# A graph kernel on one core: the last chunk of two layers' sorted sums in a loop of its own, and a bf16 part written by VectorE directly

## The chip, the cores and the metric

One core of a Trainium2 chip runs the kernel. The metric is device microseconds for one execution. The kernel before takes 13364.23 us, the median of three runs (13362.56 to 13365.14).

## What is computed

A graph of 12500 nodes and 400000 edges passes through three message passes. The edges are sorted by `dst`; the first two passes read a node row at `dst` and sum at `src`. The core of the reference, cut to what matters:

```
w = relu(edge_attr @ fc0_w1 + fc0_b1) @ fc0_w2 + fc0_b2      # per edge: 16x16 and 16x4 weights
x = node_attr[dst]
msg_s = einsum('ei,eij->ej', x, wa) * inv
msg_v = einsum('ei,eij,ec->ejc', x, wb, sh1) * inv
out = segment_sum(msg, src, N) / max(count(src), 1)           # then batch norm
w = relu(edge_attr @ fc1_w1 + fc1_b1) @ fc1_w2 + fc1_b2      # the second pass, from the first one's nodes
msg = (einsum('ei,eij->ej', s, wa) + einsum('eic,ec,eij->ej', v, sh1, wb)...) 
node1 = segment_sum(msg, src, N) / count                      # batch norm, residual, layer norm
```

A third pass (relation types, summed at `dst`) and a layer norm follow; the change does not touch them.

## The kernel before

**Groups and turns.** 640 edges (5 tiles of 128) are a group. A turn is U = 5 groups, so there are 625 groups and TURNS = 125 turns. Each engine has its own instruction stream, written by `pipelined`: a list of pairs (lag, step). In loop position `it * 5 + u` the step with lag L works on the group L positions back. Within one position the order of the list is the order on the engine. Positions whose set of active steps stays the same for at least three turns become a hardware loop; the rest is written out.

**The two convolution passes** (layer 0 and layer 1, `conv_pass`). In the main part of each group TensorE makes the edge weights in `ps_w` (`weights_first`, `weights_second`), VectorE multiplies them with the rows (`prod`), reduces to `msg`, and the float32 message is split into three bf16 parts that go into `payload`: `high` (ScalarE copies msg to bf16), `without_high` (VectorE, `rest = msg - high`), `middle` (ScalarE), `without_middle` (VectorE, `low_rest = rest - middle`) and `low` (ScalarE casts `low_rest` to bf16 and signals `payload_ready`). GpSimd then scatters the payload's 640 rows to their sorted places in DRAM, five indirect DMAs to a group (`scatter`).

**The sorted sums.** The 125 turns are CHUNKS = 5 chunks of CT = 25 turns. Once a chunk is scattered, its rows are read back in sorted order and summed per source node, with 7 reads of 640 rows ("entries") to a turn: group u of a turn takes 2, 1, 2, 1, 1 of them (`TAKEN`). For an entry, SyncE fetches `got` (`load_sorted`, which waits until TensorE has used up the same slot one turn before), ScalarE makes `code`, `far` and one of five selection matrices `which` (`relative`, `measure`, `find_which`), VectorE makes the other four (`find_which`), TensorE runs ten matmuls into a PSUM bank (`sum_block`), and VectorE adds the bank into the table `sums` (`add_block`). All of these steps have lags of OFFSET * U + 3 and more, with OFFSET = CT + 3 = 28: they run 28 turns behind the main part, and for the first 97 turns beside it. After the main part has ended, 28 turns of sums remain, still in the same `pipelined` call.

**The bank of the sums.** `banks` and `free_since` say which bank `sum_block` writes and how many groups back `add_block` must have emptied it. Layer 0 has room for one `ps_block` bank, and each sum waits for the add of the group before it. Layer 1 has two. On VectorE the add has lag after + 6; `find_which` has lag after + 4 in layer 0 and after + 3 in layer 1, so between the selection matrices of a group and its add one other group's matrices stand in layer 0, and two in layer 1.

Of the kernel before, what the change touches and what calls it, by code (L numbers as in the profile page):

```python
# [23 lines left out]
ALU = mybir.AluOpType  # L24
# [3 lines left out]
P = 128  # L28
# [3 lines left out]
G = 5  # L32
# [32 lines left out]
OFFSET = CT + 3  # L65
SR, SC = 125, E // 125
# [13 lines left out]
main_over = [False]  # L80


def pipelined(eng, steps, turns=TURNS, over=None):

    def turn_of(it, state):
        for u in range(U):
            for (lag, step), active in zip(steps, state):
                turn, slot = it + (u - lag) // U, (u - lag) % U  # L90
                if isinstance(turn, int) and not 0 <= turn < turns:
                    continue
                if active:
                    step(turn, slot)

    def state_of(it):
        first, last = zip(*((it + (0 - lag) // U, it + (U - 1 - lag) // U) for lag, _ in steps))
        if any(f < 1 <= l + 1 or f < turns <= l for f, l in zip(first, last)):
            return None
        if over and turns <= it < over:  # L100
            return None
        return tuple(0 <= f < turns for f in first)

    it, end = 0, turns + max((lag + U - 1) // U for lag, _ in steps)
    while it < end:
        main_over[0] = it >= turns
        state, stop = state_of(it), it + 1
        while stop < end and state is not None and state_of(stop) == state:
            stop += 1
        if state is None or stop - it < 3:  # L110
            for one in range(it, stop):
                turn_of(one, [True] * len(steps))
        else:
            with eng.Fori(it, stop) as turn:
                turn_of(turn, state)
        it = stop


def build(nc, x, eaT, he, ev, indices, dst_cols, dst_first, meta, w1, b1, w2, bn0, bn1, ws, wa, basis, comp, out):
    ctx = ExitStack()  # L120
    with ctx:
# [479 lines left out]
        def pass_semaphores(layer, st):  # L601
# [7 lines left out]
            low_rest_ready = named("low_rest_ready", (0, 1))  # L609
# [31 lines left out]
            return (scattered, ways_in, high_ready, rest_ready, middle_ready, low_rest_ready, payload_ready, member_ready,  # L641
# [4 lines left out]
        def edge_pass(layer, windowed, semaphores, table_rows=None):  # L646
# [3 lines left out]
            (_, _, _, _, _, _, _, _, _, _, dst_back, in_ready, rows_ready, hidden_out, added, preset, hid_mm, hid_ready, w_done, mult_done,  # L650
# [417 lines left out]
        def conv_pass(layer, semaphores, bucket_sems, sums):  # L1068
# [3 lines left out]
            (scattered, ways_in, high_ready, rest_ready, middle_ready, low_rest_ready, payload_ready, member_ready,  # L1072
# [19 lines left out]
            with ExitStack() as st:  # L1092
# [5 lines left out]
                low_rest = sb(name("low_rest"), [P, max(RING) + 1, G, nf], on=st)  # L1098
# [27 lines left out]
                def _(sp):  # L1126
# [32 lines left out]
                    def load_sorted(turn, u):  # L1159
                        batch = turn * U + u  # L1160
                        if u == 0:
                            if isinstance(turn, int):
                                for k in range(U):
                                    need(sp, scattered[k], 16 * G * min(turn + CT, TURNS))
                                    sp.sem_inc(passed)
                            elif not main_over[0]:
                                for k in range(U):
                                    need(sp, scattered[k], 16 * G * (turn + CT))
                                    sp.sem_inc(passed)
                        need(sp, block_sums, batch - U + 1)  # L1170
                        sp.sem_inc(passed)
                        for v in TAKEN[u]:
                            row = sp.value_load(entry_row[0:1, bass.ds(turn * V + v, 1)], min_val=0, max_val=E - GE)
                            sp.dma_start(got[:, v].rearrange("p g f -> p (g f)"),
                                         table[bass.ds(row, GE), :].rearrange("(p g) f -> p (g f)", p=P)).then_inc(sorted_in[v], 16)
                    need(sp, preset, presets)
                    pipelined(sp, [(0, load)] + ([(3, load_ways), (4, store_hidden)] if layer == 0 else [])
                              + [(OFFSET * U + 4, load_sorted)],
                              over=OFFSET + TURNS - CT + 1)
# [26 lines left out]
                def _(pe):  # L1206
# [71 lines left out]
                    def sum_block(turn, u):  # L1278
                        batch = turn * U + u
                        need(pe, block_added, batch - free_since[u])  # L1280
                        for v in TAKEN[u]:
# [4 lines left out]
                            for h in range(2):  # L1286
                                at = ((v - TAKEN[u][0]) * 2 + h) * ncols
                                for g in range(G):
                                    mm = nc.tensor.matmul(ps_block[:, banks[u], at:at + ncols], which[:, v, g, h * P:(h + 1) * P],  # L1289
                                                          got_parts[:, v, g, 0:ncols], start=g == 0, stop=g == G - 1)  # L1290
                        mm.then_inc(block_sums, 1)
                    if layer == 0:
                        pipelined(pe, [(1, weights_first), (0, hidden_first), (0, read_window), (1, weights_second), (0, hidden_second),
                                       (1, rank), (OFFSET * U + 5, sum_block)])
                    else:
                        pipelined(pe, [(0, read_window), (1, weights_first), (1, weights_second), (OFFSET * U + 5, sum_block)])

                @block.scalar
                def _(act):
# [46 lines left out]
                    def low(turn, u):  # L1346
                        n = turn * U + u
                        need(act, low_rest_ready, n + 1)
                        nc.scalar.activation(parts[:, u, :, 2 * nf:3 * nf], low_rest[:, RING[u]], ACT.Copy).then_inc(payload_ready, 1)

# [34 lines left out]
                    if layer == 0:  # L1385
                        pipelined(act, [(6, low), (5, high), (0, find_reads), (1, relu_first), (1, take_rows), (after + 3, relative),
                                        (5, address), (after + 3, measure), (1, relu_second), (5, middle), (after + 4, find_which)])
                    else:
                        pipelined(act, [(7, low), (5, middle), (4, high), (0, find_reads), (0, take_rows), (after + 3, relative), (4, address),
                                        (after + 3, measure), (after + 4, find_which)])  # L1390

                @block.vector
                def _(dve):
# [71 lines left out]
                    def without_middle(turn, u):  # L1465
                        n = turn * U + u
                        need(dve, middle_ready, n + 1)
                        need(dve, payload_ready, n - 1)
                        nc.vector.tensor_tensor(low_rest[:, RING[u]], rest[:, RING[u]], parts[:, u, :, nf:2 * nf],
                                                ALU.subtract).then_inc(low_rest_ready, 1)  # L1470
# [24 lines left out]
                    def add_block(turn, u):  # L1495
                        need(dve, block_sums, turn * U + u + 1)
                        for v in TAKEN[u]:
# [4 lines left out]
                            ins = nc.vector.tensor_tensor(part, ps_block[:, banks[u], at:at + 2 * ncols].rearrange("p (h f) -> p h f", h=2),  # L1502
# [4 lines left out]
                    if layer == 0:  # L1507
                        pipelined(dve, [(after + 6, add_block), (3, vectors), (1, multiply_first), (4, without_middle), (after + 4, find_which),
                                        (1, multiply_second), (0, find_member), (1, place), (3, without_high), (2, reduce)])
                    else:  # L1510
                        pipelined(dve, [(after + 6, add_block), (0, along_products), (4, without_middle), (0, along_sums), (1, reduce),
                                        (0, multiply_first), (after + 3, find_which), (2, without_high), (0, multiply_second)])
# [286 lines left out]
```

## Time and profile before

| what | us |
|---|---|
| median of three runs | 13364.23 |
| the profiled execution | 13358.99 |
| its span in the profile | 13357.1 |
| VectorE busy | 10800.3 (81%) |
| GpSimd busy | 9048.4 (68%) |
| TensorE matmul busy | 9529.8 (71%) |
| ScalarE busy | 7405.4 (55%) |

Layer 0's edge pass runs from about 340 to 4921 us of the span, layer 1's from about 5000 to 9295 us, and layer 2's after that. In the part after the main loops (4493 to 4921, and about 8970 to 9295) only the sorted sums run. A wait is read as "who stood idle <- whose end released it"; "issue" is idle time for which the profile shows no releaser.

### The profile page before, as it was taken

The page shows a single profiled execution, that of the slowest core. Times are in us where ns is not written, and L with a number is a line of the kernel's source. Part 1 is how long each engine was busy: PE and PEld are TensorE (multiplying, and loading weights), DVE is VectorE, ACT ScalarE, POOL GpSimd, SP SyncE. Part 2 cuts the span into 40 slices and gives each one's busy share as a digit, 9 for nine tenths or more (in the row PEclk, how much of TensorE's full clock was granted, in tenths as well). Part 3 has the DMA queues.
Part 4 walks back from the last instruction along what each step waited for, and adds up shares of the span by engine and source line. Part 5 has one row for each costly group of instructions (what it writes and reads, how often), then busy time and mean ns, then how long its engine had stood idle before and what let it go on. Part 6 is the DMA issues. An engine that isn't in the chain of part 4 may idle for free. (4 is left out here: it accounts for less than half of the span.)

```text
span 13357.1 us, 333458 instructions
## 1 busy us (share of the span) xinstructions
PE 9529.8 (71%) x70993; PEld 5667.3 (42%) x70994; DVE 10800.3 (81%) x24073; ACT 7405.4 (55%) x20881; POOL 9048.4 (68%) x9389
## 2 busy tenths in 40 slices
PE   2888888888888526667777776762777777777776
PEld 2545555555555424444444444442233333333332
DVE  7788999999999757678888888886677777777776
ACT  0666777777777634446666666665333333333332
POOL 0677777777777307777777777770777777777775
PEclk8999999999999758888888888885888888888887
DMA  1333444444444213334343333331222222222221
GB/s 72 91 87 96 109 107 108 108 108 108 108 108 108 74 56 64 61 67 76 75 76 75 76 75 76 75 66 40 41 40 41 40 40 40 40 40 40 40 40 30
DMA packets 1487783, 942.28 MB, mean 71 GB/s; under 512 B 780995, under 2 KB 1395115, under 8 KB 1486267
## 3 DMA queue, kind: packets, MB, share of 16 engines
q1 hardware_dynamic: 1187672, 796.44, 26.2%
q0 software_dynamic: 300000, 144.60, 6.2%
q8 instruction: 41, 0.67, 0.0%
q14 instruction: 70, 0.57, 0.0%
HBM read 729.67 MB, written 210.18 MB: 70 GB/s over the span
## 5 line engine op out<-in xcount | busy, mean ns | idle before, releaser
L767 POOL DMA_INDIRECT rows_2w<-x_tab,idx_2w x3125 | 2955.9, 946 | 1321.3 <-issue 952.0
L1197 POOL DMA_INDIRECT sorted<-payload_0w,dest_0w x3125 | 3054.3, 977 | 1123.3 <-issue 1022.1
L1197 POOL DMA_INDIRECT sorted<-payload_1w,dest_1w x3125 | 3015.0, 965 | 991.5 <-issue 903.6
L816 PE MATMUL ps_w_2w<-rel_parts,onehot_2w 128*128 128x272 bf16 x9375 | 1917.3, 322 | 1004.8 <-DVE prod_2w L1011 936.5
L1242 PE MATMUL ps_w_1w<-w_sb,hid_1w 128*128 128x320 f32 x6250 | 2335.5, 531 | 30.6 <-DVE prod_1w L1430 29.5
L1242 PE MATMUL ps_w_0w<-w_sb,hid_0w 128*128 128x320 f32 x6250 | 2012.4, 453 | 339.9 <-DVE prod_0w L1430 277.6
L877 ACT ACTIVATE in_window_2w<-distance_2w,ones 128x640 f32<-128x640 f32 x625 | 517.4, 828 | 2323.8 <-PE ps_sum_2w L832 2323.7
L1242 PEld LDWEIGHTS ps_w_1w<-w_sb,hid_1w 128*128 128x128 f32 x6250 | 1390.2, 233 | 641.6 <-issue 314.0
L816 PEld LDWEIGHTS ps_w_2w<-rel_parts,onehot_2w 128*128 128x128 bf16 x9375 | 724.0, 105 | 1899.9 <-DVE prod_2w L1011 1082.7
L1011 DVE TENSOR_TENSOR prod_2w<-ps_w_2w,rows_2w 128x544 f32<-128x544 f32 x1250 | 1030.9, 862 | 588.1 <-DMA rows_2w<-x_tab,idx_2w 575.6
L832 PE MATMUL ps_sum_2w<-in_window_2w,msg_2w 128*32 128x128 f32 x6250 | 1433.1, 316 | 4.9 <-DVE msg_2w L1047 4.9
L1430 DVE TENSOR_TENSOR prod_1w<-ps_w_1w,rows_1w 128x640 f32<-128x640 f32 x1250 | 1230.1, 984 | 250.8 <-PE ps_w_1w L1242 246.2
L1242 PEld LDWEIGHTS ps_w_0w<-w_sb,hid_0w 128*128 128x128 f32 x6250 | 1089.7, 190 | 753.4 <-DVE prod_0w L1430 438.5
L1430 DVE TENSOR_TENSOR prod_0w<-ps_w_0w,rows_0w 128x640 f32<-128x640 f32 x1250 | 1232.4, 986 | 28.7 <-PE ps_w_0w L1242 19.1
L1447 DVE TENSOR_REDUCE msg_1w<-prod_1w 128x80 f32<-128x1600 f32 x625 | 1135.0, 1816 | 7.3 <-issue 0.3
L1447 DVE TENSOR_REDUCE msg_0w<-prod_0w 128x100 f32<-128x1600 f32 x625 | 1130.8, 1809 | 0.0
L872 ACT ACTIVATE distance_2w<-places,from_first_2w 128x128 f32<-128x128 f32 x3125 | 981.2, 389 | 110.9 <-DVEq L930 30.0
L1229 PE MATMUL ps_in_1w<-window_1w,reads_1w 128*128 128x32 bf16 x9375 | 341.3, 179 | 977.6 <-ACT reads_1w L1309 960.5
L1028 DVE TENSOR_REDUCE msg_2w<-prod_2w 128x85 f32<-128x1360 f32 x625 | 974.6, 1559 | 0.0
L1213 PE MATMUL ps_in_0w<-feat_0w,w_sb 128*96 128x320 f32 x2500 | 887.3, 437 | 109.2 <-ACT rows_0w L1332 95.7
L1289 PE MATMUL ps_block_0w<-got_0w,which_0w 128*128 128x85 bf16 x8750 | 502.3, 219 | 503.6 <-DVEq L1505 498.8
L1319 ACT ACTIVATE hid_0w<-ps_in_0w,b_sb 96x320 f32<-96x320 f32 x1250 | 651.1, 521 | 376.3 <-PE ps_in_0w L1213 306.0
(305 smaller groups left out, 15202.7 us busy)
## 6 DMA issues: line engine op xcount, KB each, us to landing
got_0w<-sorted SPq DMA_DIRECT2D x875, 120.0 KB
targets_0w<-short SPq DMA_DIRECT2D x625, 160.0 KB
targets_1w<-short SPq DMA_DIRECT2D x625, 160.0 KB
types_2w<-short SPq DMA_DIRECT2D x625, 160.0 KB
feat_0w<-eaT SPq DMA_DIRECT2D x625, 120.0 KB
hidden<-hid_0w SPq DMA_DIRECT2D x625, 120.0 KB
hid_1w<-hidden SPq DMA_DIRECT2D x625, 120.0 KB
got_1w<-sorted SPq DMA_DIRECT2D x875, 65.0 KB
```

Of the source, the lines that this page charges most:

```text
L767: nc.gpsimd.indirect_dma_start(out=rows[:, u, g, :], out_offset=None, in_=table, in_offset=bass.IndirectOffsetOnAxis(ap=idx[:, u, frm, g:g ...
L816: mm = nc.tensor.matmul(ps_w[:, g, 0:wcols], onehot[:, u, g * P:(g + 1) * P], rel_parts[:, k, :], start=k == 0, stop=k == 2)
L832: mm = nc.tensor.matmul(ps_sum[0:fw, u % 3, 0:P], msg[:, u, g, start:start + fw], in_window[:, u, g, :], start=g == 0, stop=g == G - 1)
L872: ins = nc.scalar.activation(distance[:, g * P:(g + 1) * P], places[:], ACT.Abs, bias=from_first[:, bass.ds(n * G + g, 1)], scale=-1.0)
L1011: nc.vector.tensor_tensor(prod[:, RING[u], g0:g1, :].rearrange("p g (j i) -> p g j i", i=ni), ps_w[:, g0:g1, 0:wcols].rearrange("p g (j i) ...
L1028: nc.vector.reduce_sum(msg[:, u, :, 0:nj], prod[:, RING[u]].rearrange("p g (j i) -> p g j i", i=ni), AX.X).then_inc(msg_ready if layer == ...
L1197: nc.gpsimd.indirect_dma_start(out=table, out_offset=bass.IndirectOffsetOnAxis(ap=dest[:, u, g:g + 1], axis=0), in_=payload[:, u, g, :], i ...
L1213: nc.tensor.matmul(ps_in[0:DH, 0:GE // 2], w1_sb[:], feat[:, u, c * (GE // 2):(c + 1) * (GE // 2)], start=True, stop=True).then_inc(hid_mm, 1)
L1242: mm = nc.tensor.matmul(ps_w[:, g, 0:W], hid[:, u, g * P:(g + 1) * P], w2_sb[:, layer, :], start=True, stop=True)
L1319: nc.scalar.activation(hid[0:DH, u, c * (GE // 2):(c + 1) * (GE // 2)], ps_in[0:DH, 0:GE // 2], ACT.Relu, bias=b1_sb[:]).then_inc(hid_read ...
L1430: nc.vector.tensor_tensor(prod[:, RING[u], g0:g1, :].rearrange("p g (j i) -> p g j i", i=ni), ps_w[:, g0:g1, 0:W].rearrange("p g (j i) -> ...
L1447: nc.vector.reduce_sum(msg[:, u, :, 0:nj], prod[:, RING[u]].rearrange("p g (j i) -> p g j i", i=ni), AX.X).then_inc(msg_ready if layer == ...
```

## The change

1. `pipelined` takes `first`, and a step may carry an end turn of its own as third member. The sorted-sum steps of layers 0 and 1 end in the shared call at turn BESIDE = TURNS - CT = 100.
2. A second `pipelined(..., first=BESIDE)` on each engine does turns 100 to 124 of the sums. There the sums go to `ps_w[:, u]` (five banks, free after the last multiply) and wait only for the add of five groups back. On VectorE the order is `find_which` (lag 0), add (lag 2); on ScalarE `find_which` (1), `relative` (0), `measure` (0). SyncE waits once for all scatters ahead of it.
3. `low`, `low_rest` and their semaphore are gone: `without_middle` writes the payload's low part as bf16 and signals `payload_ready`; it no longer waits for `payload_ready` of two groups back.

```
-def pipelined(eng, steps, turns=TURNS, over=None):
+def pipelined(eng, steps, first=0, turns=TURNS):
...
                     pipelined(sp, [(0, load)] + ([(3, load_ways), (4, store_hidden)] if layer == 0 else [])
-                              + [(OFFSET * U + 4, load_sorted)],
-                              over=OFFSET + TURNS - CT + 1)
+                              + [(OFFSET * U + 4, load_sorted, BESIDE)])
+                    for k in range(U):
+                        sp.wait_ge(scattered[k], 16 * G * TURNS)
+                    pipelined(sp, [(0, load_late)], first=BESIDE)
...
+                    def sum_late(turn, u):
+                        need(pe, block_added, turn * U + u - U + 1)
+                        sum_into(ps_w[:, u], turn, u)
...
+                    pe.wait_ge(mult_done, 2 * NG)
+                    pipelined(pe, [(0, sum_late)], first=BESIDE)
...
-                    def low(turn, u):
-                        n = turn * U + u
-                        need(act, low_rest_ready, n + 1)
-                        nc.scalar.activation(parts[:, u, :, 2 * nf:3 * nf], low_rest[:, RING[u]], ACT.Copy).then_inc(payload_ready, 1)
...
+                    pipelined(act, [(1, find_which), (0, relative), (0, measure)], first=BESIDE)
...
                         need(dve, middle_ready, n + 1)
-                        need(dve, payload_ready, n - 1)
-                        nc.vector.tensor_tensor(low_rest[:, RING[u]], rest[:, RING[u]], parts[:, u, :, nf:2 * nf],
-                                                ALU.subtract).then_inc(low_rest_ready, 1)
+                        nc.vector.tensor_tensor(parts[:, u, :, 2 * nf:3 * nf], rest[:, RING[u]], parts[:, u, :, nf:2 * nf],
+                                                ALU.subtract).then_inc(payload_ready, 1)
...
-                        pipelined(dve, [(after + 6, add_block), (3, vectors), (1, multiply_first), (4, without_middle), (after + 4, find_which),
+                        pipelined(dve, [(after + 6, add_block, BESIDE), (3, vectors), (1, multiply_first), (4, without_middle), (after + 4, find_which, BESIDE),
...
+                    pipelined(dve, [(0, find_which), (2, add_late)], first=BESIDE)
```

**VectorE, layer 0, the loop over the last sums.** The rows are the engine's program in order; `which_0w` are selection matrices (x4 is one entry), `sums_0w` the add of one entry, TENSOR_LOAD the read of its column into a register. Before, the head of that loop (the add of a one-entry group, then the matrices of the one-entry group two positions on):

```order
L114 UNCONDITIONAL_BRANCH
L114 ISA
L1499 ISA
L1499 TENSOR_LOAD entry_col
L1499 ISA x2
L1502 ISA
L1502 TENSOR_TENSOR sums_0w<-ps_block_0w,sums_0w 128x2x85
L77 REGISTER_ALU
L77 ISA x2
L1492 TENSOR_SCALAR which_0w<-span,code_0w 128x256 x4
```

In the changed kernel, the head of the new loop:

```order
L111 UNCONDITIONAL_BRANCH
L111 ISA
L78 ISA
L1490 TENSOR_SCALAR which_0w<-span,code_0w 128x256 x4
L78 REGISTER_ALU
L1490 TENSOR_SCALAR which_0w<-span,code_0w 128x256 x4
L78 ISA
L1503 ISA
L1503 TENSOR_LOAD entry_col
L1503 ISA x2
L1506 ISA
L1506 TENSOR_TENSOR sums_0w<-ps_w_0w,sums_0w 128x2x85
```

The matrices of a group now come first and the add behind them; that add is of the group two back (lags 0 and 2) and reads `ps_w`. Before, the add followed the matrices of the group one on (lags +6 and +4).

**ScalarE, layer 0, main loop.** Before, around the cast of the low part:

```order
L1344 ACTIVATE payload_0w<-rest_0w 128x5x28
L77 ISA
L1381 ACTIVATE which_0w<-far_0w,ones 128x256
L1349 ACTIVATE payload_0w<-low_rest_0w 128x5x28
L77 REGISTER_ALU
L1339 ACTIVATE payload_0w<-msg_0w 128x5x28
```

In the changed kernel:

```order
L1347 ACTIVATE payload_0w<-rest_0w 128x5x28
L78 ISA
L1379 ACTIVATE which_0w<-far_0w,ones 128x256
L78 REGISTER_ALU
L1342 ACTIVATE payload_0w<-msg_0w 128x5x28
```

One instruction to a group has gone, and with it the place where ScalarE stands until VectorE has made `low_rest`.

## Rows read from the trace of the kernel before

**Rows 1.** Stretches: length, busy PE, PEld, DVE, ACT, POOL (count), clock, DMA share, GB/s.
```profile
2000.00:4400.00 2400.00, 2014.02 (x16614) 1358.24 (x16613) 2283.08 (x5349) 1886.66 (x5417) 1750.07 (x1782) 1.00 0.42 108
4550.00:4900.00 350.00, 134.21 (x1618) 114.77 (x1615) 190.57 (x805) 184.87 (x485) 0.00 (x0) 0.50 0.21 57
6500.00:8900.00 2400.00, 1696.65 (x14726) 1165.16 (x14727) 2137.65 (x5286) 1534.95 (x4611) 1824.21 (x1889) 0.86 0.39 75
9000.00:9280.00 280.00, 83.35 (x1700) 73.25 (x1700) 184.90 (x846) 185.35 (x505) 0.00 (x0) 0.50 0.17 40
```

**Rows 2.** Stretches for sums_0w, then sums_1w, alone: DVE busy (adds, one per entry).
```profile
4550.00:4900.00 350.00, 53.97 (x161) 0.50 0.21 57
...
9000.00:9280.00 280.00, 43.51 (x170) 0.50 0.17 40
```

**Rows 3.** VectorE's waits, 4550:4900, then 9000:9280: us in total, times, longest.
```profile
DVE sums_0w L1502 <- PE ps_block_0w L1289: 95.7, 69, 1.7
DVE sums_0w L1502 <- DVE sums_0w L1502: 24.0, 46, 0.5
DVE which_0w L1492 <- DVE sums_0w L1502: 20.8, 70, 0.3
DVE which_0w L1492 <- ACT code_0w L1368: 14.7, 45, 0.3
...
DVE which_1w L1492 <- DVE sums_1w L1502: 31.3, 102, 0.3
DVE sums_1w L1502 <- DVE sums_1w L1502: 29.3, 49, 0.6
DVE sums_1w L1502 <- issue: 28.5, 97, 0.6
DVE which_1w L1492 <- ACT code_1w L1368: 6.2, 19, 0.3
```

**Rows 4.** Timeline, layer 0's last sums: start us, us, instruction, [idle before <- releaser].
```profile
4700.84 1.59 PE L1289 MATMUL ps_block_0w<-got_0w,which_0w 128*128 128x85 bf16 x20 [1.51 <-DVEq L1505]
...
4703.31 0.34 DVE L1502 TENSOR_TENSOR sums_0w<-ps_block_0w,sums_0w 128x170 f32 x1 [1.57 <-PE ps_block_0w L1289]
4704.15 0.34 DVE L1502 TENSOR_TENSOR sums_0w<-ps_block_0w,sums_0w 128x170 f32 x1 [0.51 <-DVE sums_0w L1502]
...
4704.78 0.88 PE L1289 MATMUL ps_block_0w<-got_0w,which_0w 128*128 128x85 bf16 x10 [2.35 <-DVEq L1505]
```

**Rows 5.** Timeline, SyncE's fetches and ScalarE's first use of two of them.
```profile
4703.36 0.34 SPq L1174 DMA_DIRECT2D got_0w<-sorted  x1
...
4704.53 0.34 SPq L1174 DMA_DIRECT2D got_0w<-sorted  x1
...
4706.71 0.30 ACT L1368 ACTIVATE code_0w<-got_0w,entry_code 128x5 f32<-128x5 f32 x1 [0.87 <-DMA got_0w<-sorted]
4707.21 1.66 DVE L1492 TENSOR_SCALAR which_0w<-span,code_0w 128x256 bf16<-128x256 bf16 x8 [0.34 <-ACT code_0w L1368]
```

**Rows 6.** VectorE's wait at the very end of layer 0's sums (timeline).
```profile
4921.17 0.34 DVE L1502 TENSOR_TENSOR sums_0w<-ps_block_0w,sums_0w 128x170 f32 x1 [1.96 <-PE ps_block_0w L1289]
```

**Rows 7.** Waits of VectorE, 2000:4400, and of GpSimd, 6500:8900.
```profile
DVE msg_0w L1454 <- DVE sums_0w L1502: 73.8, 287, 0.3
...
POOL sorted L1197 <- issue: 541.9, 1777, 0.3
```

**Rows 8.** Timeline, layer 1's first low part and first scatter.
```profile
5024.62 0.24 DVE L1469 TENSOR_TENSOR low_rest_1w<-rest_1w,payload_1w 128x80 f32<-128x80 f32 x1
...
5028.46 0.96 POOL L1197 DMA_INDIRECT sorted<-payload_1w,dest_1w  x1 [38.82 <-ACT payload_1w L1349]
```

**Rows 9.** Groups by form: count, busy us, mean ns, idle before us and releasers.
```profile
L1349 ACT ACTIVATE payload_0w<-low_rest_0w 128x140 bf16<-128x140 f32 x625 | 199.8, 320 | 429.0 <-DVE low_rest_0w L1469 426.7 <-issue 2.3
L1469 DVE TENSOR_TENSOR low_rest_0w<-rest_0w,payload_0w 128x140 f32<-128x140 f32 x625 | 195.4, 313 | 83.8 <-ACT payload_0w L1344 83.0 <-DVE sums_0w L1502 0.2
L1462 DVE TENSOR_TENSOR rest_0w<-msg_0w,payload_0w 128x140 f32<-128x140 f32 x625 | 183.5, 294 | 69.3 <-ACT payload_0w L1339 68.9
```

## What the change is expected to do

> **What bounds the kernel now.** I read the stretches first, because busy shares over the whole span mix stages with different limits, and then asked in each stage who waits for whom.
>
> In layer 0's main part with sums beside it VectorE is busy 2283.08 of 2400 us, 95% [rows 1]. Most of the rest is a wait on itself: 73.8 us before `msg_0w`, for the add ahead of it [rows 7]. Nothing there waits for ScalarE (79% busy), so VectorE sets this stage.
>
> In layer 1's main part VectorE has 11% to spare, and GpSimd issues 1889 scatters in 2400 us, one every 1.27 us [rows 1]. Its gaps are the same 0.3 us before each, with no releaser [rows 7]: five scatters are 6.35 us, and that is the pace of a group. GpSimd sets this stage; what ScalarE or VectorE save in it turns into waiting.
>
> After the main parts only sums are left, and no engine is full. Layer 0 does 161 entries in 350 us, 2.174 us each; layer 1 does 170 in 280 us, 1.647 us each [rows 2]. In both, VectorE and ScalarE are busy about 55 to 66%, TensorE less [rows 1]. The reader is to see in [rows 3] that the idle time differs in kind. In layer 0 VectorE waits 95.7 us for TensorE's bank; in layer 1 it waits only for its own adds, for issue, and a little for `code`. [rows 4] show the ring in layer 0: TensorE fills the one bank, VectorE starts the add as soon as TensorE is done, and TensorE starts the next sum 2.35 us after its last because VectorE must first have emptied the bank. In layer 1 VectorE is the pace: it is never idle for another engine but for 6.2 us.
>
> **The change, part by part.**
>
> *Layer 0, turns 100 to 124, 175 entries.* Five banks take away the ring, and the lags 0 and 2 put two groups of matrices between a group's own and its add, which is the order of layer 1's last sums. So I price the new loop as layer 0's own VectorE work with layer 1's gaps. Own work: 190.57 / 161 = 1.184 us an entry [rows 1, 2]. Gaps: (280 - 184.90) / 170 = 0.559 us an entry, from the same rows. Together 1.743 us, 12.2 us a turn against 15.2 now. Saved: (2.174 - 1.743) x 175 = **75.4 us**. Both ends: with no gaps at all it would be (2.174 - 1.184) x 175 = 173 us; if the waits for TensorE stay, 0. I take the layer 1 gaps, because the instructions and their order are the same and only the operand widths differ.
>
> Is another engine then late? ScalarE's work is 184.87 / 161 = 1.15 us an entry, 8.0 us a turn; TensorE has 134.21 / 161 = 0.83 us an entry at the clock of 0.50 (its 1.2 GHz level) that the stretch shows [rows 1, 2]. Both fit into 12.2.
>
> *Turns 97 to 99* stay in the shared call, in one bank, at the old 15.2 us: no gain.
>
> *Layer 1, turns 100 to 124.* It already has the order and nothing of another engine to wait for. I cost it at nothing. If the wait for `code` went too, 6.2 / 170 x 175 = 6 us; if its gaps vanished, 98 us (0.559 x 175).
>
> *The seam.* VectorE now drains turn 99 before it starts turn 100. The last add of a drain waited 1.96 us for TensorE [rows 6]. Once more in each layer: **4 us lost**. Fetches of turn 100 are not held longer than now, since the old code also waits for all scatters before them, and SyncE needs only the slot of turn 99 to be free.
>
> *`low` goes.* ScalarE loses 625 instructions of 320 ns in layer 0, and a stall of 427 us before them [rows 9], and as many in layer 1. In layer 0 that is hidden: VectorE is the bound and does not wait for what ScalarE would now do sooner. In layer 1 it is hidden behind GpSimd. If those covers were gone the 320 ns would be worth up to 200 us. What is late next is what was late before. One place is not covered: GpSimd in layer 1 stands until its first payload. VectorE has the first low part at 5024.62 + 0.24, and the first scatter starts at 5028.46 [rows 8]; with some 0.3 us for the signal it can start 3.3 us earlier, and a stage paced by GpSimd keeps that: **3 us gained**.
>
> *The subtraction that writes bf16* is not in the trace. Nearest are the same subtraction with a float32 result, 313 ns, and the one before it, 294 ns, which has the same strided bf16 operand [rows 9]. Losing one wait may bring the 313 to 294: 625 x 0.019 = 12 us gained in layer 0, where VectorE is full. A dearer write would lose as directly: 0.1 us more each is 63 us. I take no difference.
>
> **Sum:** 75 + 3 - 4 = 74 us. The profiled execution took 13358.99 us (span 13357.1), 5 us under the median of 13364.23; it would come to 13285, the median to **13290 us**, 0.55% faster. What a measurement of this kernel tells from no change is about 0.2%, 27 us.
>
> **The rivals.**
>
> *A. VectorE's gaps vanish with the ring.* The next add depends on the last only through semaphores; if the late loop has work queued, the gaps might close. Layer 0 would then save 173 us and layer 1 98 us: 13364 + 4 - 3 - 271 = 13094; layer 0 alone, 13192. Against it: layer 1 has two banks and matrices queued, and still idles 0.56 us an entry [rows 3], and 0.51 us lie between two adds of one bank [rows 4]. The Trainium skill, page "VectorE: DVE Perf Modes", section "The DRAIN you can't avoid", says that the semaphore between chained Vector operations costs nothing extra. By that rule the 0.51 us would not be there; this trace disagrees, and the sum goes by the trace.
>
> *B. The fetch becomes the new ring.* A slot of `got` is fetched again only after its sum. For a two-entry group: sum ends 4702.43, second fetch issued 4704.53, `code` begins 4706.71, matrices 4707.21 to 4708.87 [rows 4, 5], then 1.6 us of sums: about 8.1 us around, under 12.2. The landing is 2.18 us; it would have to grow by 4 us to bind, and by 7 us to eat all of the gain. Layer 0's main part moves 108 GB/s where this loop wants some 71 (57 x 15.2 / 12.2) [rows 1]. If this or ScalarE's chain holds the loop at 14.5 us a turn, only 18 us are saved: 13347. The Trainium skill, page "DMA: Bandwidth & Descriptors", section "Anatomy of one DMA — SWDGE (gpsimd) path", puts about 2.0 us of fixed cost on a DMA, most of it the write receipt; by it a fetch cannot get faster either, and an estimate for 120 KB is 2.3 us.
>
> *C. Slower: a half-word write costs VectorE more.* The place is the subtraction in layer 0's main part, where VectorE is 95% busy. If the 140 bf16 elements took two more passes, 0.29 us each, 625 of them are 184 us: 13290 + 184 = 13474. It cancels the gain from 0.12 us on and makes the kernel measurably slower from 0.16 us. Against it: ScalarE writes the same 140 bf16 elements from float32 in 320 ns [rows 9], and VectorE's 1.66 us for eight bf16 `which` of 256 elements [rows 5] are 0.21 us each; neither row hints at such a cost.
>
> *D. The loop does not do what it says.* If VectorE's wait for TensorE in layer 0 came from late `which` matrices and not from the bank, five banks would change nothing: 13365. Against it: TensorE's own wait is put down to VectorE's signal of an emptied bank (L1505) [rows 4].
>
> **How the numbers follow.** Forecast, with 25 us either way for the gaps, the seam and the 313 ns: 0.74. A: 0.08. B: 0.07. C: 0.04. D: 0.03. The rest, 0.04, is a main part that gains some tens of us. The range reaches from 13240 (gaps shrink by a third, or the subtraction also gains) to 13325 (half of the gain held back by B). Faster by over 0.2%: forecast, A, the rest and a part of B, 0.90. Within 0.2%: most of B, D, a weak C, 0.07. Slower: 0.03.
>
> **What the profile after would show.** Layer 0's late loop at 12.2 us a turn with VectorE's waits for `ps_w_0w` under 10 us in all; right if its idle time reads like layer 1's, wrong if it names PE or `code`. Layer 1's late loop unchanged at 11.5 us a turn. VectorE's subtraction at 290 to 315 ns. Layer 0's main part still 6.7 us a group, layer 1's 6.35 us, first scatter 3 us earlier. ScalarE's busy time down by layer 0's 200 us and what layer 1's casts take, with no gain of its own. The prediction is wrong if a main part changes its pace, or the late loop's gaps are not layer 1's.

## The result, and the profile after

The changed kernel takes 13220.17 us (median of 4 runs, 13217.40 to 13223.43), the kernel before 13364.57 us (4 runs, 13362.56 to 13365.14): a ratio of 0.9892, 95% interval 0.9875 to 0.9909. It gained 144 us where 74 were forecast, and lies 20 us below the range. The profiled execution took 13219.7 us, span 13217.9.

Five instants cut the span into pieces: the start of the last message reduction of layer 0, in each layer the first add that combines the sums, and layer 1's first and last scatter.

| piece, us | before | after | gained | forecast |
|---|---|---|---|---|
| layer 0, to its last message | 4486.4 | 4465.7 | 20.7 | 0 |
| layer 0, last message to combining add | 435.3 | 335.6 | 99.7 | 71 |
| to layer 1's first scatter | 106.8 | 103.0 | 3.8 | 3 |
| layer 1, first to last scatter | 3966.8 | 3970.0 | -3.2 | 0 |
| layer 1, last scatter to combining add | 300.3 | 281.3 | 19.0 | -2 |
| after that | 4061.6 | 4062.3 | -0.7 | 0 |

These are the last four of the five instants, from the timeline after.

```profile
4801.26 3.02 DVE L1520 TENSOR_TENSOR sums_0w<-sums_0w 128x2744 f32<-128x2744 f32 x1
...
4904.28 0.96 POOL L1192 DMA_INDIRECT sorted<-payload_1w,dest_1w  x1 [34.56 <-DVE payload_1w L1467]
...
8874.30 0.96 POOL L1192 DMA_INDIRECT sorted<-payload_1w,dest_1w  x1 [0.30 <-issue]
...
9155.61 1.79 DVE L1520 TENSOR_TENSOR sums_1w<-sums_1w 128x1568 f32<-128x1568 f32 x1
```

The stretches after, read against [rows 1]: layer 0's main part, then the late loops (columns: length, busy PE, PEld, DVE, ACT, POOL with counts, clock, DMA share, GB/s).

```profile
2000.00:4400.00 2400.00, 2026.41 (x16728) 1365.57 (x16727) 2288.54 (x5388) 1791.69 (x5098) 1731.96 (x1796) 1.00 0.42 108
4550.00:4790.00 240.00, 126.50 (x1494) 105.44 (x1492) 172.58 (x746) 169.11 (x450) 0.00 (x0) 0.50 0.29 77
8900.00:9140.00 240.00, 85.76 (x1539) 69.71 (x1535) 165.38 (x767) 175.19 (x466) 0.00 (x0) 0.50 0.18 43
```

The adds of sums_0w and sums_1w alone in those two loops, against [rows 2]:

```profile
4550.00:4790.00 240.00, 49.85 (x150) 0.50 0.29 77
...
8900.00:9140.00 240.00, 39.22 (x154) 0.50 0.18 43
```

Layer 0's late loop takes 240 / 150 = 1.60 us an entry (2.174 before, forecast 1.743), layer 1's 240 / 154 = 1.558 (1.647 before). VectorE's work in layer 0 is 172.58 / 150 = 1.150 us an entry and its gaps are 0.45; the forecast had 1.184 and 0.559.

VectorE's waits in the two late loops, against [rows 3] (us in total, times, longest):

```profile
DVE which_0w L1490 <- DVE sums_0w L1506: 18.2, 63, 0.3
DVE which_0w L1490 <- ACT code_0w L1366: 16.3, 22, 0.7
DVE sums_0w L1506 <- DVE sums_0w L1506: 15.6, 43, 0.5
DVE sums_0w L1506 <- issue: 10.9, 64, 0.2
DVE which_0w L1490 <- PE ps_w_0w L1290: 6.5, 21, 0.3
...
DVE sums_1w L1506 <- DVE sums_1w L1506: 22.0, 44, 0.6
DVE which_1w L1490 <- DVE sums_1w L1506: 18.5, 65, 0.3
DVE which_1w L1490 <- ACT code_1w L1366: 16.4, 23, 0.8
DVE sums_1w L1506 <- issue: 11.0, 66, 0.2
```

No add waits for TensorE any more. What matters more stands in layer 1, where VectorE's work and its order are what they were. One turn there had these gaps on VectorE in the timeline, first in the kernel before, then in the changed one:

```profile
9054.91 0.26 DVE L1502 TENSOR_TENSOR sums_1w<-ps_block_1w,sums_1w 128x96 f32 x1 [0.62 <-issue]
...
9057.44 0.26 DVE L1502 TENSOR_TENSOR sums_1w<-ps_block_1w,sums_1w 128x96 f32 x1 [0.27 <-issue]
9058.30 0.26 DVE L1502 TENSOR_TENSOR sums_1w<-ps_block_1w,sums_1w 128x96 f32 x1 [0.60 <-DVE sums_1w L1502]
```

```profile
9055.11 1.66 DVE L1490 TENSOR_SCALAR which_1w<-span,code_1w 128x256 bf16<-128x256 bf16 x8 [0.73 <-ACT code_1w L1366]
...
9060.42 0.25 DVE L1506 TENSOR_TENSOR sums_1w<-ps_w_1w,sums_1w 128x96 f32 x1
9061.09 0.26 DVE L1506 TENSOR_TENSOR sums_1w<-ps_w_1w,sums_1w 128x96 f32 x1 [0.41 <-DVE sums_1w L1506]
```

The 0.62 us has only moved: it is the place where the loop goes round, and after the change it stands as 0.73 us before the first matrices of a turn. The saving is in the two adds that follow a long run of matrices: their gaps were 0.27 and 0.60 us and are none and 0.41, 0.46 us less in a turn. The waits of TensorE in the same stretches say why; this is layer 1 before, then after:

```profile
PE ps_block_1w L1289 <- DVEq L1505: 197.4, 97, 3.8
```

```profile
PE ps_w_1w L1290 <- DVE which_1w L1490: 140.7, 146, 2.3
PE ps_w_1w L1290 <- ACT which_1w L1379: 13.4, 7, 2.3
```

Before, 97 of TensorE's waits in layer 1 ended with VectorE's signal of an emptied bank. It was the ring of [rows 4] again, with two banks: the late sum showed on VectorE as the 0.27 us called "issue". I had not read TensorE's waits there, since VectorE's named only itself.

In layer 0's main part the two subtractions after, against [rows 9], in 2000:4400 (count, busy us, mean ns, idle before):

```profile
L1461 DVE TENSOR_TENSOR rest_0w<-msg_0w,payload_0w 128x140 f32<-128x140 f32 x359 | 106.5, 297 | 0.0
L1467 DVE TENSOR_TENSOR payload_0w<-rest_0w,payload_0w 128x140 bf16<-128x140 f32 x359 | 105.6, 294 | 0.0
```

### The profile page after: what moved, and what is told of

Read it like the earlier page. It is cut to its first block and busy times, and to the rows that moved or that the text cites. A ratio compares the mean times of both kernels' runs of the same rounds, so it can differ in the third digit from the quotient of the medians.

```text
span 13217.9 us, 330447 instructions
## 1 busy us (share of the span) xinstructions
PE 9562.3 (72%) x70993; PEld 5676.1 (43%) x70994; DVE 10773.4 (82%) x24073; ACT 7124.7 (54%) x19631; POOL 9016.9 (68%) x9389
## 5 line engine op out<-in xcount | busy, mean ns | idle before, releaser
L1192 POOL DMA_INDIRECT sorted<-payload_0w,dest_0w x3125 | 3018.9, 966 | 1138.0 <-issue 1002.6
L828 PEld LDWEIGHTS ps_sum_2w<-in_window_2w,msg_2w 128*32 128x32 f32 x6250 | 466.6, 116 | 889.3 <-issue 883.7
```

The costliest lines, as they stand in the source:

```text
L828: mm = nc.tensor.matmul(ps_sum[0:fw, u % 3, 0:P], msg[:, u, g, start:start + fw], in_window[:, u, g, :], start=g == 0, stop=g == G - 1)
L1192: nc.gpsimd.indirect_dma_start(out=table, out_offset=bass.IndirectOffsetOnAxis(ap=dest[:, u, g:g + 1], axis=0), in_=payload[:, u, g, :], i ...
```

## The experiments

Each kernel ran beside the kernel before on its own chip, and these chips differ by up to 18 us (13362 to 13380), so a kernel is read by its difference to that. The last three columns are the pieces of its profiled execution, as in the table above: layer 0 to the last message, its tail, layer 1's tail.

| kernel | us | before, same chip | ratio (95%) | to message | tail 0 | tail 1 |
|---|---|---|---|---|---|---|
| changed kernel | 13220.2 | 13364.6 | 0.9892 | 4465.7 | 335.6 | 281.3 |
| loop_only | 13238.6 | 13361.6 | 0.9909 (0.9892-0.9925) | 4488.1 | 331.9 | 276.1 |
| low_only | 13341.6 | 13361.6 | 0.9985 (0.9976-0.9995) | 4466.4 | 435.4 | 298.9 |
| late_one_bank | 13337.7 | 13361.6 | 0.9982 (0.9973-0.9992) | 4468.1 | 439.5 | 294.3 |
| late_two_banks | 13279.2 | 13378.6 | 0.9926 (0.9910-0.9943) | 4468.3 | 366.8 | 294.3 |
| late_lag1 | 13256.8 | 13367.1 | 0.9918 (0.9901-0.9934) | 4464.0 | 358.3 | 291.4 |
| late_act_order | 13219.7 | 13361.6 | 0.9894 (0.9878-0.9911) | 4464.3 | 335.7 | 281.5 |
| late_unrolled | 13160.0 | 13367.1 | 0.9844 (0.9827-0.9860) | 4465.5 | 303.4 | 245.7 |
| late_from_97 | 13216.8 | 13380.0 | 0.9879 (0.9863-0.9896) | 4465.1 | 322.0 | 276.3 |
| unrolled_from_97 | 13159.1 | 13380.0 | 0.9836 (0.9819-0.9852) | 4466.1 | 289.3 | 246.0 |
| all_unrolled_97 | 13158.4 | 13380.0 | 0.9836 (0.9820-0.9853) | 4466.7 | 289.5 | 246.8 |
| main_unrolled | 13114.8 | 13380.0 | 0.9803 (0.9787-0.9819) | 4424.1 | 289.2 | 246.2 |
| extra_wait | 13231.0 | 13367.1 | 0.9898 (0.9881-0.9915) | 4476.6 | 331.9 | 276.1 |
| wait_on_act | 13246.0 | 13378.6 | 0.9902 (0.9885-0.9919) | 4479.7 | 332.2 | 275.9 |
| f32_target | 13226.0 | 13367.1 | 0.9894 (0.9878-0.9911) | 4464.3 | 335.6 | 281.3 |
| spare_cast | 13239.7 | 13378.6 | 0.9897 (0.9880-0.9913) | 4468.0 | 335.3 | 281.4 |

Kernels with the same main part agree there within 4 us (4464.0 to 4468.3). Two stretches that no edit touches vary by more than ten: that of layer 1's scatters runs from 3966.8 to 3978.5 us, and the one behind layer 1's tail from 4061.6 to 4074.6. A profiled execution lies up to 18 us from its kernel's median (late_one_bank 13356.1 against 13337.7). So below some 10 us the pieces are better evidence than the total.

**loop_only and low_only: the two parts apart.**

```diff
+ def low(turn, u): ... nc.scalar.activation(parts[..low..], low_rest[:, RING[u]], ACT.Copy)   # loop_only
+ need(dve, payload_ready, n - 1); nc.vector.tensor_tensor(low_rest[:, RING[u]], ...)
```

> The late loop alone: ScalarE casts the low part again from a float32 tile, and the subtraction waits for that cast. Theory 1 (two separate gains: the loop is worth the 99.7 us of layer 0's tail and the 19.0 us of layer 1's, the subtraction the 20.7 us of layer 0's main part): 13364.6 - 119 = 13246 us, the last message of layer 0 at 4486 us as before, the loops at 1.58 and 1.54 us an entry, the subtraction at 313 ns. Rival 1 (layer 0's main part gains from how the program's loops are now cut, and not from the subtraction): 13225 us, last message at 4466 us.

> The other part alone: the kernel before, with the subtraction that writes bf16 into the payload and no cast or wait behind it. Theory 1: 13364.6 - 20.7 - 3.8 = 13340 us; last message of layer 0 at 4466 us, tails at 435 and 300 us as before. Rival 1 (the subtraction is worth nothing, as it was forecast): 13361 us, last message at 4486 us. A third possibility, that without the cast ScalarE also makes the tails shorter, cannot be, since no cast is in them; it would show as a time below 13335 us.

The loop alone gains 123 us (119 expected), the subtraction alone 20 (24 expected); together they make the 144. The main part follows the subtraction (4466.4 against 4488.1), the tails follow the loop, but for 4 and 5 us that loop_only's tails are shorter than the changed kernel's; the last section has what differs there.

**late_one_bank, late_two_banks: the banks.**

```diff
- need(pe, block_added, turn * U + u - U + 1); sum_into(ps_w[:, u], turn, u)
+ need(pe, block_added, turn * U + u - free_since[u]); sum_into(ps_block[:, banks[u]], turn, u)   # one
+ need(pe, block_added, turn * U + u - (0, 2, 1, 1, 1)[u]); sum_into(ps_w[:, (0, 1, 0, 1, 0)[u]], turn, u)   # two
```

> The changed kernel, but the late loop's sums go into the banks of before (one in layer 0, two in layer 1), with their waits; loop, lags and ScalarE's order stay. Theory 1 (the banks are the gain of both loops): layer 0 back to about 15.2 us a turn (2.17 us an entry), layer 1 to 11.5 us (1.647), together some 104 + 19 = 123 us: 13343 us. Rival 2 (the order of the three engines' work in the loop of its own is the gain, the banks only allow it): 13225 us, loops at 1.58 and 1.54 us an entry. My forecast, which gave layer 1 nothing for its banks, needs layer 1 at 1.54 here.

> The changed kernel with layer 1's two banks and its waits in the late loop of both layers. Theory 7 (the forecast took layer 1's gaps as VectorE's own, but part of them was the wait for two banks): layer 0's late loop comes out near the forecast's 1.743 us an entry (against 1.58 with five banks), 25 to 28 us more, and layer 1's loses its 13 us: 13255 to 13261 us. Rival 7 (two banks are as good as five in layer 0, the forecast's gaps were wrong for another reason): 13233 us, layer 0 at 1.60.

With the banks of before, layer 0's tail is 439.5 us, 4 more than before: without banks the late loop gains nothing, its turns take 15.40 us against 15.18. Layer 1's tail is 294.3 us: 13 of its 19 us come from the banks. The other 6 come from turns 97 to 99: once the shared call ends at turn 100, their steps fall into no hardware loop and stand written out. The adds that end turns 96 and 99 in layer 1, before, then after:

```profile
8973.75 0.26 DVE L1502 TENSOR_TENSOR sums_1w<-ps_block_1w,sums_1w 128x96 f32 x1 [0.31 <-issue]
...
9008.58 0.26 DVE L1502 TENSOR_TENSOR sums_1w<-ps_block_1w,sums_1w 128x96 f32 x1 [0.62 <-issue]
```

```profile
8851.59 0.26 DVE L1506 TENSOR_TENSOR sums_1w<-ps_block_1w,sums_1w 128x96 f32 x1
...
8880.98 0.26 DVE L1506 TENSOR_TENSOR sums_1w<-ps_block_1w,sums_1w 128x96 f32 x1 [0.89 <-DVE sums_1w L1506]
```

The three turns take 29.4 us instead of 34.8, in late_one_bank as well; in layer 0, held by its one bank, they take 44.3 instead of 45.6. The late loop with two banks runs at 11.51 us a turn in layer 1, as before (11.56).

Two banks in layer 0 decide the question. The tail is 366.8 us, 68.5 less than before, where I had forecast 71; five banks take another 31.2 us off (25 to 28 expected). The stretch of late_two_banks, its waits of VectorE and of TensorE:

```profile
4560.00:4780.00 220.00, 100.02 (x1241) 88.30 (x1242) 143.37 (x613) 137.36 (x365) 0.00 (x0) 0.50 0.25 68
...
DVE sums_0w L1506 <- DVE sums_0w L1506: 18.0, 35, 0.5
DVE which_0w L1490 <- DVE sums_0w L1506: 16.6, 53, 0.3
DVE sums_0w L1506 <- PE ps_w_0w L1290: 16.1, 18, 0.9
...
PE ps_w_0w L1290 <- DVEq L1509: 120.8, 53, 3.6
```

It does 123 entries in 220 us, 1.789 us each, of which 16.1 us are adds that wait for TensorE. TensorE's 53 waits are for an emptied bank, as in layer 1 before. Its time is close to the 1.743 us that I had forecast, in part by luck, for the forecast had under 10 us of such waits; the changed kernel has another loop. The Trainium skill, page "Perfetto Trace Analysis", section "Matmuls", says that independent groups of matmuls should rotate through PSUM banks so that emptying one overlaps the next group; the step from two banks to five, 31 us, agrees.

**late_lag1, late_act_order: the order inside the late loop.**

```diff
- pipelined(dve, [(0, find_which), (2, add_late)], first=BESIDE)
+ pipelined(dve, [(0, find_which), (1, add_late)], first=BESIDE)                    # late_lag1
- pipelined(act, [(1, find_which), (0, relative), (0, measure)], first=BESIDE)
+ pipelined(act, [(0, relative), (0, measure), (1, find_which)], first=BESIDE)      # late_act_order
```

> The changed kernel with one group of matrices, not two, between a group's matrices and its add (the distance that layer 0 had). It separates the banks from the distance. Theory 1 (banks alone): a sum takes TensorE 0.9 to 1.7 us behind the matrices, and the next group's matrices take VectorE 0.9 to 1.7 us, so an add would wait up to 1 us where a short group follows a long one: 0.2 to 0.5 us an entry, 13290 to 13390 us. Rival 2 (the distance does not matter once there are five banks): 13220 us.

> The changed kernel with ScalarE's order in the late loop as before: code and distance of a group first, then the matrix of the group before. Theory 3 (this order gives nothing, ScalarE has time to spare): 13220 us, loops at 1.58 and 1.54 us an entry. Rival 3 (the order made TensorE's matrices early and is part of the gain): both loops 0.05 to 0.1 us an entry slower, 13238 to 13255 us, and TensorE's waits name ScalarE's matrix instead of VectorE's.

One group of matrices between matrices and add costs 22.7 us in layer 0 and 10.1 in layer 1: the distance matters, but less than the banks, and less than I expected from the lengths of the groups (34 us over the changed kernel's own difference, where 70 to 170 were expected). ScalarE's order is worth nothing.

**late_unrolled, late_from_97, unrolled_from_97, all_unrolled_97, main_unrolled: VectorE's gaps.**

```diff
+ if flat or state is None or stop - it < 3:      # every turn written out instead of eng.Fori
+ pipelined(dve, [(0, find_which), (2, add_late)], first=BESIDE, flat=True)
+ BESIDE = TURNS - OFFSET                         # the four other kernels: late turns 97 to 124
+ pipelined(sp, [(0, load_sorted)], first=BESIDE, turns=TURNS - CT)   # the same four, ahead of the wait for all scatters
```

> The changed kernel with VectorE's late calls written out instead of looped (the other engines keep their loops). In the loop VectorE idles 0.45 us an entry in layer 0, and each turn has one gap of 0.74 us where the loop goes round, against 0.31 elsewhere; the unrolled turns 97 to 99 show 0.22 and 0.42 us where the loop has 0.31 and 0.51. Theory 4 (VectorE's own register work and the loop's turn-round set these gaps): about 0.5 us for the turn-round and 4 x 0.09 + 2 x 0.1 us for the rest, 1 us a turn less: 50 us over both layers, 13170 us. Rival 4 (the gaps are the signals between dependent instructions and the wait for code): 13220 us, with the same gaps.

> The changed kernel with turns 97 to 99 in the late calls too: the shared calls end with the last message, and 28 turns have five banks. Theory 1 (the one bank costs the three turns of layer 0 some 3.6 us each, 14.6 against 11.0): 13220 - 11 = 13209 us. Rival 6 (the work of the drained turns is hidden beside the last messages, or the seam moves and costs as much): 13220 us or above.

> Both of what helped or should help: turns 97 to 124 in VectorE's late calls, written out. Theory 4 with theory 1: 13160 - 11 - 3 turns x 2 layers x 1 us = 13143 us. If the unrolled loop is already held by ScalarE (busy 160.6 of 200 us in it) or by fetches, only the bank's part shows or none: 13150 to 13160 us.

> As the one before, with TensorE's and ScalarE's late calls written out too. If VectorE alone sets the pace: the same time as that one within 3 us, 13143 us. If ScalarE's or TensorE's loops give late matrices or codes, whose waits take a part of VectorE's remaining 0.27 us of idle time an entry: up to 10 us less.

> As the one with turns 97 to 124 written out on VectorE, and VectorE's main calls of layer 0 written out as well. In that part VectorE is 95% busy and idles 0.25 us a group before the small product (74 us of 2400 behind an add). Theory 4 (the register work of the loop is the cause, 0.1 to 0.2 us a group, and the turn-round 0.4 us a turn): 60 to 160 us less than the 13143 us, 12985 to 13085 us. Rival 4 (the signals between the instructions are the cause): 13143 us.

Written out, VectorE's late calls save 32.2 us in layer 0 and 35.6 in layer 1, more than the 25 that I expected of each. First a turn of the changed kernel's loop in layer 0 (VectorE, and of ScalarE the code of the last row's first entry), then the same calls written out:

```profile
4613.46 0.33 DVE L1506 TENSOR_TENSOR sums_0w<-ps_w_0w,sums_0w 128x170 f32 x1
4613.60 0.30 ACT L1366 ACTIVATE code_0w<-got_0w,entry_code 128x5 f32<-128x5 f32 x1 [1.47 <-DVE which_0w L1490]
4614.00 0.34 DVE L1506 TENSOR_TENSOR sums_0w<-ps_w_0w,sums_0w 128x170 f32 x1 [0.21 <-DVE sums_0w L1506]
4614.65 0.88 DVE L1490 TENSOR_SCALAR which_0w<-span,code_0w 128x256 bf16<-128x256 bf16 x4 [0.31 <-PE ps_w_0w L1290]
4615.69 0.34 DVE L1506 TENSOR_TENSOR sums_0w<-ps_w_0w,sums_0w 128x170 f32 x1 [0.17 <-issue]
...
4617.30 0.34 DVE L1506 TENSOR_TENSOR sums_0w<-ps_w_0w,sums_0w 128x170 f32 x1 [0.17 <-issue]
4618.16 0.34 DVE L1506 TENSOR_TENSOR sums_0w<-ps_w_0w,sums_0w 128x170 f32 x1 [0.53 <-DVE sums_0w L1506]
4619.24 1.66 DVE L1490 TENSOR_SCALAR which_0w<-span,code_0w 128x256 bf16<-128x256 bf16 x8 [0.74 <-ACT code_0w L1366]
```

```profile
4603.10 0.80 DVE L1506 TENSOR_TENSOR sums_0w<-ps_w_0w,sums_0w 128x170 f32 x2
4604.12 0.88 DVE L1490 TENSOR_SCALAR which_0w<-span,code_0w 128x256 bf16<-128x256 bf16 x4 [0.22 <-ACT code_0w L1366]
4605.00 0.33 DVE L1506 TENSOR_TENSOR sums_0w<-ps_w_0w,sums_0w 128x170 f32 x1
4605.55 0.88 DVE L1490 TENSOR_SCALAR which_0w<-span,code_0w 128x256 bf16<-128x256 bf16 x4 [0.22 <-DVE sums_0w L1506]
4606.43 0.33 DVE L1506 TENSOR_TENSOR sums_0w<-ps_w_0w,sums_0w 128x170 f32 x1
4607.20 0.34 DVE L1506 TENSOR_TENSOR sums_0w<-ps_w_0w,sums_0w 128x170 f32 x1 [0.43 <-DVE sums_0w L1506]
```

In the loop, 0.31 us (once a turn 0.24) lie between an add and the next matrices, 0.17 between matrices and an add, and 0.74 where the loop goes round. Written out, the first is 0.22, the second and the third are gone. The trace puts the 0.74 down to ScalarE's code, but the code of that entry was done at 4613.90, 5.3 us before its matrices at 4619.24. In this late loop every entry's code is ready 4.3 us or more ahead. So rival 4 falls: most of these gaps are what VectorE does between its instructions in a loop. Whether that is the register work for addresses and counts or the loop's branch was not separated. The gap of 0.43 us between the two adds of one bank stays where a short run of matrices precedes them; behind a long one the two take 0.80 us together.

Turns 97 to 99 in the late calls gain 13.6 us in layer 0's tail (322.0 against 335.6; 11 expected) and 14.1 us where the late calls are written out. In the first case 3 of the 13.6 us, and layer 1's 5.0, come with a shorter turn-round of the loop (0.61 for 0.74 us, see the last section); in the second case layer 1 gains nothing. Writing out TensorE and ScalarE too gives nothing, so VectorE alone sets the late pace. With layer 0's main calls written out as well, that part ends 42 us earlier (4424.1), less than the 60 to 160 expected (rows of main_unrolled, 2000:4400):

```profile
2000.00:4400.00 2400.00, 2046.57 (x16949) 1386.18 (x16950) 2297.25 (x5457) 1817.47 (x5157) 1761.05 (x1820) 1.00 0.42 110
...
L1454 DVE TENSOR_TENSOR msg_0w<-msg_0w,way_0w 128x60 f32<-128x60 f32 x363 | 80.6, 222 | 80.1 <-DVE sums_0w L1507 67.6 <-issue 12.5
```

A group is 15 instructions of VectorE. The looped main part, with 2288.54 us for 5388 instructions, has 6.371 us of work and 0.310 of idle time a group; written out it has 6.315 and 0.282. Over the 485 groups that have sums beside them (97 turns) these are 27 and 14 us. So two thirds of the gain stand in VectorE's busy time, its instructions following each other closer, and one third in its idle time.

This kernel takes 0.9803 of the time of the kernel before on the same chip (0.9787 to 0.9819), the best of all.

**extra_wait, wait_on_act, f32_target, spare_cast: the subtraction.**

```diff
+ need(dve, payload_ready, n - 1)       # extra_wait: its own count, long true
+ need(dve, high_ready, n + 1)          # wait_on_act: ScalarE's count, true already
+ nc.vector.tensor_tensor(low_rest[:, RING[u]], rest[:, RING[u]], ...)      # f32_target
+ nc.scalar.activation(spare_out[:, u], spare_in[:], ACT.Copy)              # spare_cast, behind payload_ready
```

> The changed kernel with a second wait put back before the subtraction that writes bf16 (for its own count of two groups ago, long true). Of layer 0's 20 us in the main part, 625 x 22 ns = 14 us are the subtraction (316 to 294 ns) and the rest idle time. Theory 5 (the removed wait instruction is the saving): 13240 us and the subtraction at 313 ns. Rival 5 (it is the bf16 destination): 13220 us and 294 ns.

> The changed kernel, but the subtraction writes its float32 result into a tile of its own and nothing casts it, so the payload's low part stays zero (that part of the computation is left out). Theory 5 (the wait was the cost): 13220 us, subtraction at 294 ns. Rival 5 (a bf16 destination is written faster than a float32 one): 13234 us or more, subtraction at 313 ns.

> The changed kernel with a second wait before the subtraction, now on ScalarE's count of high parts, which is true before the wait in front of it is. A wait on VectorE's own count cost about 11 us there. Theory 8 (a wait on another engine's semaphore costs as much as one on its own): 13220 + 11 = 13231 us, subtraction at 300 ns. Rival 8 (it costs what the removed wait did): 13240 us, subtraction at 313 ns.

> The changed kernel with a cast of the same size still on ScalarE, from a constant tile into one that nobody reads, released by the subtraction as the old cast was. The forecast's claim (ScalarE's 320 ns a group are hidden in both layers): 13220 us. Rival 9 (ScalarE's cast takes VectorE's time, by what it holds or by delaying its other work): up to 9 us more, 13229 us.

The subtraction in layer 0's main part (2000:4400), in the kernel before, in extra_wait and in f32_target:

```profile
L1469 DVE TENSOR_TENSOR low_rest_0w<-rest_0w,payload_0w 128x140 f32<-128x140 f32 x357 | 112.9, 316 | 0.0
...
L1468 DVE TENSOR_TENSOR payload_0w<-rest_0w,payload_0w 128x140 bf16<-128x140 f32 x358 | 107.3, 300 | 0.0
...
L1468 DVE TENSOR_TENSOR low_rest_0w<-rest_0w,payload_0w 128x140 f32<-128x140 f32 x359 | 105.4, 294 | 0.0
```

A float32 target takes the same 294 ns and the main part keeps its 4464.3 us: the bf16 write is neither dearer nor cheaper. One more wait, which holds up nothing, makes the main part 10.9 us longer on VectorE's own count and 14.0 us on ScalarE's. The price falls only where sums run beside the messages: from the first message reduction to that of group 135 all kernels take 836 to 840 us. So it is 22 and 29 ns for each of the 485 groups with sums, and the removed wait gave 43. ScalarE's cast on its own leaves the main part within the scatter (4468.0). So 11 to 14 of the 20.7 us are the removed wait instruction. The other 7 to 10 are not explained. They stand mostly in the subtraction itself, 316 against 300 ns, which is 8 us for 485 groups. It was not a late cast: in the kernel before, the cast of two groups ago, for which that wait stood, had ended 7.3 us or more before every one of the 625 subtractions. Target, cast and ScalarE's semaphore were each tried alone, and none gives the 16 ns. The Trainium skill, page "VectorE: DVE Perf Modes", section "The DRAIN you can't avoid", reports no cost for a semaphore after each of eight copies; a separate wait in an engine that is 95% busy has a price here, the 22 to 29 ns.

## Why the prediction was wrong, step by step

- **Layer 0's late loop priced with layer 1's gaps: the step that failed.** The mechanism was right (the bank ring goes, VectorE becomes the pace, no other engine is late) and the size was off: the term of 1.743 us an entry measured 1.60. I read layer 1's 0.559 us of gaps an entry as VectorE's own because its waits named only its adds, issue and code. Part of them, 0.46 us a turn or 0.065 an entry, was a second ring, of two banks, and the changed kernel has five. Two smaller differences add to it. The gaps between two adds of one bank are 0.51 and 0.21 us a turn in layer 0 and 0.59 and 0.41 in layer 1, 0.04 us an entry. VectorE's own work came to 1.150 us and not 1.184. In tails: late_two_banks gains 68.5 us in layer 0 against my 71, five banks gain 99.7.
- **Layer 1's late turns at nothing: the same mistake.** They gained 19 us with turns 97 to 99, 13 by the banks in turns 100 to 124 and 6 by the three turns that stand written out. My bound of 98 us held it, the value I took did not.
- **The subtraction at no difference: the second failed size.** It gained 20.7 us in the main part; the 12 us that I gave as an upper case, "losing one wait may bring the 313 to 294", names what gives 11 to 14 of them; the rest has no cause yet. The main part's pace, which was to stay, went from 6.73 to 6.68 us a group. Being on VectorE in its full stage, such a saving cannot hide.
- **Turns 97 to 99, the seam.** Turn 100 takes 12.7 us in layer 0 and 12.6 in layer 1 where the turns behind it take 11.25 and 10.96: the seam costs 3 us in both together, near the 4 forecast. That turns 97 to 99 stay in layer 0's one bank costs some 11 to 14 us that the change leaves on the table.
- **`low` hidden, 3 us at layer 1's first scatter.** Right: 3.8 us; the same cast put back on ScalarE lengthens no piece before the scatters.
- **Rivals.** A, that the gaps vanish, comes out wrong with the loop and half right without it: written out, 32 and 36 us more go. B, fetches as the ring, did not happen: in layer 0's late loop every code is ready 4.3 us or more before its matrices, and the loop written out is faster still. The section of the Trainium skill cited under B, page "DMA: Bandwidth & Descriptors", is on DMAs that GpSimd issues, and these fetches are SyncE's, so the 2.18 us of the rows counts and not its estimate. C is excluded by f32_target; its sum was wrong too, since two passes of 0.29 us for 625 groups are 368 us, and 184 is one. D is excluded by late_one_bank, which brings the old time back with the old bank.

Of the 70 us missed, 28.7 are layer 0's tail, 21.0 layer 1's, and 20.7 the subtraction.

## What to carry to other kernels

Before an engine's idle time is taken as its own and carried to another loop, read the waits of the engine that feeds it: a shortage of buffers shows on the side that waits to fill them, and on the other side may stand as "issue". On an engine that is full, count wait instructions and turns of a hardware loop as work: a wait cost 22 to 29 ns, a loop's turn-round 0.3 to 0.4 us more than the same gap elsewhere in the turn. If the loop is short and its engine is the pace, write it out.

## What the runs showed of the hardware

- VectorE's gaps depend on whether its calls stand in a hardware loop: 0.31 against 0.22 us between an add and the next matrices, and 0.74 us at the turn-round. With the late calls written out, both tails together lose 68 us.
- The same loop has a different turn-round in another program. In loop_only, extra_wait and wait_on_act, which have one instruction more per group ahead of it on VectorE, the tails are 332 and 276 us, against 335.6 and 281 in the others with that loop; late_from_97, with less written out ahead of the loop, is like those three (0.61 us in layer 0, a tail of 276.3 in layer 1). In loop_only the gap is 0.61 us:

```profile
4606.76 1.46 DVE L1498 TENSOR_SCALAR which_0w<-span,code_0w 128x256 bf16<-128x256 bf16 x7 [0.61 <-ACT code_0w L1373]
```

  0.13 us less in 25 turns is 3.3 of the 3.7 us in layer 0. In layer 1 one more gap, between two adds, is 0.28 for 0.41 us. What in the program's place decides it was not tried.
- A gap that the profile puts down to another engine can be the waiting engine's own: the 0.74 us named ScalarE, whose code was ready 5.3 us earlier, and went when VectorE's loop was written out.
- A wait instruction that holds up nothing costs VectorE 22 to 29 ns a group in the stage where it is 95% busy with sums beside the messages. In the first 135 groups, where it is 80% busy (481 of 600 us in 500:1100), no price shows.
